# Transposes of the identity in TensorE's waits, and one pair of query and key transposes moved, in a two-layer conditioned transformer

### Which function is being tuned?

```python
# layer 0: LayerNorm, GELU;  layer 1: RMSNorm, rotary positions, gated SiLU
mod = silu(c) @ w_ada + b_ada                      # layer 1: c @ ada_w.T + ada_b
shift_msa, scale_msa, gate_msa, shift_mlp, scale_mlp, gate_mlp = split(mod, 6)
h = norm(x) * (1.0 + scale_msa) + shift_msa
q, k, v = heads(h @ w_qkv)                         # layer 1: q, k = rope(rmsnorm(q)), rope(rmsnorm(k))
attn = softmax(einsum('bhqd,bhkd->bhqk', q, k) * scale)
o = einsum('bhqk,bhkd->bhqd', attn, v) @ w_proj + b_proj
x = x + gate_msa * o
h2 = norm(x) * (1.0 + scale_mlp) + shift_mlp
m = gelu(h2 @ w_fc1 + b_fc1) @ w_fc2 + b_fc2       # layer 1: (silu(h2 @ w1.T) * (h2 @ w3.T)) @ w2.T
x = x + gate_mlp * m
```

### What was edited?

A new step `occupy` makes TensorE wait until the last read of a PSUM bank is over and then issue a number of 128x128 transposes of the identity into that bank; nobody reads what they write. There are 82 of them: 13 ahead of the first product, 14, 12 and 10 in the three tails, 12 in the two attention loops (three at each of four places), 14 ahead of the first `qT` transposes of layer 1, and 7 ahead of a pair of maxima of its head group 1. Besides, at one place in layer 1's attention loop (layer 1, group 0, key tile 2) the `qT` transposes of group 2 are issued behind `values` and `sums` instead of ahead of them.

```diff
+    def settled(self, pe, bank):
+        if bank in self.read:
+            earlier, last = self.read[bank]
+            pe.wait_ge(*earlier.at(last))
...
             s = [product[0], update[0], product[1], stats[0], update[1], product[2], apply[0], stats[1], update[2], turn[0],
                  product[3], apply[1], stats[2], turn[1], update[3], apply[2], turn[2], rows[0], rows[1], outs[0], stats[3],
-                 outs[1], apply[3], rows[2], turn[3], outs[2]]
+                 ("occupy", 3, b), outs[1], apply[3], ("occupy", 2, b + 1), rows[2], ("occupy", 2, b), turn[3], outs[2],
+                 ("occupy", 5, b + 1)]
         else:
             s = [*product, update[0], update[1], stats[0], update[2], stats[1], rows[0], update[3], apply[0], rows[1],
-                 outs[0], stats[2], turn[0], apply[1], outs[1], stats[3], turn[1], apply[2], apply[3],
-                 rows[2], turn[2], turn[3], outs[2]]
+                 outs[0], stats[2], ("occupy", 3, b), turn[0], apply[1], outs[1], stats[3],
+                 ("occupy", 6 if stage == 0 else 2, b + 1), turn[1], apply[2], apply[3],
+                 rows[2], turn[2], ("occupy", 1, b), turn[3], outs[2], ("occupy", 4, b + 1)]
...
-          ("split", ("qk", 0, 0), "dve", "dve", "pool"), ("mod_out", 0, SCALE_MSA, 7), ("turn", 0, 3)]
+          ("split", ("qk", 0, 0), "dve", "dve", "pool"), ("mod_out", 0, SCALE_MSA, 7), ("turn", 0, 3), ("occupy", 13, 4)]
...
-            s += [q(0), k(0), ("stack", l, 0), ("rms", 1, 1), ("square", 1, 2), v(0), maximum(0, 0), v(1), ("rms", 1, 2),
+            s += [("occupy", 14, 4), q(0), k(0), ("stack", l, 0), ("rms", 1, 1), ("square", 1, 2), v(0), maximum(0, 0), v(1), ("rms", 1, 2),
...
-                  ("rope", 1, 3), maximum(1, 1)]
+                  ("rope", 1, 3), ("occupy", 7, O_BANK), maximum(1, 1)]
...
-                s += [("scores", l, g, kt, h) for h in range(GH)] + ahead[:3]
+                early = 1 if (l, g, kt) == (1, 0, 2) else 3
+                s += [("scores", l, g, kt, h) for h in range(GH)] + ahead[:early]
+                if (g, kt) in ((0, 0), (0, 1)):
+                    s += [("occupy", 3, S_BANK)]
                 if kt or g:
                     s += [("values", *before), ("sums", *before)]
-                s += ahead[3:]
+                s += ahead[early:]
...
+                elif kind == "occupy":
+                    n, b = step[1:]
+                    banks.settled(pe, b)
+                    for _ in range(n):
+                        pe.transpose(bank[b][:, 0:P], ident[:], ident[:])
```

More of the change, by code:

```diff
@@ L40 @@
 AROWS = KROWS + 2
+O_BANK, S_BANK = 6, 7
 SCALE = float(HD) ** -0.5
@@ L351, in build_program @@
         bank = [psum[:, i, :] for i in range(8)]
-        O_BANK, S_BANK = 6, 7
         x_in = [signal(f"x{t}_in", 16) for t in range(TT)]
```

### What did one profiled run look like?

One profiled execution on the slowest core, in us unless ns is written; L12 is line 12 of the kernel. 1 busy time (PEld: TensorE's weight loads), 2 busy tenths in 40 slices (PEclk: granted clock), 3 DMA queues, 4 the chain that ended last, 5 costly groups with the idle time before them and its releaser, 6 DMA issues.

```text
span 493.1 us, 6013 instructions; the slowest of 8 cores (489.6 to 493.1 us)
## 1 busy us (share of the span) xinstructions
PE 450.0 (91%) x2204; PEld 294.6 (60%) x2204; DVE 290.6 (59%) x345; ACT 203.7 (41%) x332; POOL 126.2 (26%) x134
## 2 busy tenths in 40 slices
PE   1779999999998999999989797799999989999996
PEld 0556663333464888888748664334336568888874
DVE  1467835769664964643535868768775467514225
ACT  2361144578416623423364233656573565202000
POOL 5430004023242600200135779731622200000000
PEclk9999998999997999999969988699999899999999
DMA  7839921543416093242052051454822344300002
GB/s 212 286 123 252 208 69 54 129 110 109 171 35 222 13 286 96 75 171 85 1 191 86 0 128 29 102 120 125 186 87 86 113 143 142 115 0 1 0 0 86
DMA packets 30759, 54.87 MB, mean 111 GB/s; under 512 B 3637, under 2 KB 4917, under 8 KB 30730
## 3 DMA queue, kind: packets, MB, share of 16 engines
q1 hardware_dynamic: 29722, 54.40, 38.2%
q10 hardware_dynamic: 1008, 0.08, 0.1%
HBM read 40.71 MB, written 1.05 MB: 85 GB/s over the span
## 4 chain that ended last, share of the span: by engine, by line
PE 64%; issue 14%; DVE 7%; POOL 4%; ACT 4%; DMA 3%; POOLq 2%; SPq 1%; DVEq 1%; ACTq 0%
PE psum L605 10%; PE psum L606 9%; PE psum L607 9%; PE psum L740 6%; PE psum L748 6%; PE psum L730 5%; PE psum L712 4%; DMA raw<-in_qk 3%; PE psum L618 3%; PE psum L619 3%; PE psum L620 3%; POOL sinv L1132 2%; DVE row_max L1066 2%; ACT probs L918 2%; POOLq L1131 1%
## 5 line engine op out<-in xcount | busy, mean ns | idle before, releaser
L1066 DVE TENSOR_REDUCE row_max<-psum 128x2 f32<-128x1024 f32 x64 | 75.0, 1214 | 21.2 <-PE psum L712 21.2
L918 ACT ACTIVATE probs<-psum 128x512 f32<-128x512 f32 x128 | 66.3, 604 | 38.3 <-PE psum L730 38.0
L605 PE MATMUL psum<-h_high,w_high 128*128 128x512 f32 (+1 forms) x184 | 73.9, 402 | 7.4 <-DVE h_low L1042 7.4
L606 PE MATMUL psum<-h_low,w_high 128*128 128x512 f32 (+1 forms) x184 | 72.5, 394 | 0.0
L607 PE MATMUL psum<-h_high,w_low 128*128 128x512 f32 (+1 forms) x184 | 72.5, 394 | 0.0
L605 PEld LDWEIGHTS psum<-h_high,w_high 128*128 128x128 f32 (+1 forms) x184 | 34.7, 189 | 20.2 <-issue 10.6
L618 PE MATMUL psum<-stacks,qk 128*128 128x512 f32 (+1 forms) x108 | 42.4, 392 | 0.2 <-DVE stacks L461 0.2
L620 PE MATMUL psum<-stacks,qk 128*128 128x512 f32 (+1 forms) x108 | 42.1, 389 | 0.0
L619 PE MATMUL psum<-stacks,qk 128*128 128x512 f32 (+1 forms) x108 | 42.1, 389 | 0.0
L730 PE MATMUL psum<-stacks 98*128 98x512 f32 x128 | 41.5, 443 | 0.5 <-DVE row_max L1066 0.2
L461 DVE TENSOR_TENSOR w_low<-raw,w_high 128x2048 fp32r<-128x2048 f32 (+2 forms) x16 | 38.1, 2384 | 3.4 <-ACT w_high L449 2.9
(11 more groups left out here) (131 smaller groups left out, 732.9 us busy)
## 6 DMA issues: line engine op xcount, KB each, us to landing
raw<-in_mod SPq DMA_DIRECT2D x12, 1024.0 KB, 6.2
stacks<-qk SPq DMA_DIRECT2D x96, 128.0 KB, 2.4
raw<-in_a SPq DMA_DIRECT2D x6, 1024.0 KB, 6.2
raw<-in_down SPq DMA_DIRECT2D x6, 1024.0 KB, 7.0
raw<-in_qk SPq DMA_DIRECT2D x4, 1024.0 KB, 12.7
raw<-in_v SPq DMA_DIRECT2D x2, 1024.0 KB, 8.1
raw<-in_proj SPq DMA_DIRECT2D x2, 1024.0 KB, 8.0
raw<-in_g SPq DMA_DIRECT2D x2, 1024.0 KB, 5.3
```

What stands on the lines that cost most here:

```text
L605: pe.matmul(target, sh, mh, start=(i == 0), stop=False)
L606: pe.matmul(target, sh, ml, start=False, stop=False)
L918: act.activation(probs[:, kt % 2, h, :], bank[b], ACT.Exp, scale=SCALE).then_inc(*exped.post((l, g, kt, h)))
L1066: dve.tensor_reduce(row_max[:, g % 2, heads, qt], psum[:, b:b + 2, :], AX.X, ALU.max).then_inc(*max_read.post((l, g, qt, pair)))
```

### How fast was the old version?

| | |
|---|---|
| time, median of 3 | 494.65 us |
| the profiled execution's own time | 494.88 us |
| its span on the slowest core (2) | 493.1 us |
| spans of the eight cores | 489.6 to 493.1 us |
| TensorE busy | 450.0 us (91%) |
| VectorE, ScalarE, GpSimd busy | 290.6, 203.7, 126.2 us |
| mean granted TensorE clock, core 2 | 0.962 |
| mean granted clock, the cores | 0.955 to 0.976 |
| TensorE's share of the chain that ended last | 64% |

### Did it help?

New time over old: 0.9895, so faster.

The changed kernel took 489.88 us (489.38 to 490.6, four runs), the kernel before 495.12 us (494.54 to 496.95, four runs): a ratio of 0.9895 with a 95% interval of 0.987 to 0.992, or 5.24 us less. Run once more beside its kernel before (494.95 us), it took 489.22 us, a ratio of 0.9892 (0.9852 to 0.9932). Seven of the later kernels ran on two chips on which every kernel, the one before too, was some 2% slower with a lower clock in the dense stages; each is compared with the kernel before on its own chip, on the first of the two by medians without an interval. A ratio with an interval leaves out the executions in which one die was slowed, so that it can differ by half a microsecond from the difference of the medians.

The account below looks back on a forecast made before the run. TensorE was taken to set the pace where full-width matmuls follow low-clock stretches. Gains by place made 10 us if the clock held everywhere; half was counted, less up to 1.7 us loop cost, giving 489.7 us, range 485.5 to 495.6 us.

Parts of the forecast that it names:

- The mechanism: In TensorE's waits: transposes fill them, so the clock falls later or not at all; 10 us if held everywhere, half counted.
- The term for the second tail and what follows: Second tail and behind it: 10 matmuls in the low window where a full one holds 24; 3 us gained.
- The first and third tail: First and third tail, where part of the gain ends in waits for split activations: 1.5 and 0.5 us gained.
- The start's 1.5 us: Ahead of the first product: 13 transposes take 3.5 us of a 4.49 us wait; 1.5 us if the clock is up.
- the twelve transposes of the two attention loops: In the attention loops: a cost of up to 12 x 0.14 = 1.7 us where there is no wait.
- The term behind its first query transposes: Layer 1: 14 transposes fit a 3.62 us wait ahead of its first query transposes; 1.5 us gained behind it.
- The 1 us for the stretch at about 310 us: At 310 us: 1 us gained, since VectorE is busy there for 3.82 of 5 us.
- The moved pair: The moved pair lets values and sums run in a wait of 2.37 us: 1 us gained.
- tails and start: The start's 1.5 us, the second tail's 3 us, and the first and third tails' 1.5 and 0.5 us.

Follow-up runs that it names:

- the first comparison: The changed kernel, with all 82 transposes and the moved pair, against the kernel before: 489.88 us against 495.12 us, a ratio of 0.9895.

### Why was the prediction right, and where its terms were off?

**The mechanism held.** I had said that the transposes would keep TensorE's clock from falling in its waits, and counted on 5 us; measured were 5.2 and 5.7 us. The main cause is the clock, which the transposes kept at full speed through waits in which it had fallen: the time at 0.50 went from a mean of 35.8 us per core to 17.3, and layer 0's attention loop, the stage in which the length varies least, from 59.7 to 58.5 us. With the 82 transposes alone, the pair left in place, the kernel took 0.9894 of the kernel before (5.3 us of 504.3 us less, interval 0.9824 to 0.9965) with 18.8 us at 0.50; with the moved pair alone it took 0.9968 (1.6 us less) with 34.0 us at 0.50. The columns that the transposes move are what does it. Ordinary matmuls of the identity in their place gave 0.9903 and 9.8 us at 0.50; the same matmuls with one column in place of 128, at the same places and nearly the same length, gave 1.014 and 41.6 us.

**The term for the second tail and what follows was 3 us; it measured 1.2 at most.** I read it from core 2, where the low stretch lasted 10.2 us; on five of the eight cores it lasted 3.4 us. The slowest core's trace shows its own bad luck in where the clock falls. Even the 1.2 us, one execution against one, is not firm: that stage took 36.95 us before and 35.71 after, but on the slower chips 36.1 to 36.7 us without transposes in it and 36.0 to 36.6 with them. The first and third tail were put at 2 us and gave 0.8.

**The start's 1.5 us did not come.** I had let 13 transposes, at 0.27 us each, fill 3.5 us of the wait and raise the clock ahead of the first product. The stretch from the first product to the first scores became 0.2 us longer, and its first matmul takes 0.77 us, the low clock's length, on seven of eight cores, as it did on all eight before. There are two ways to this. On four cores of the changed kernel, core 2 among them, the clock was already full when the transposes came; they then took 1.58 us, not 3.5, left 4.2 to 5.3 us of wait, and the clock fell in it. On three the transposes ran at the low clock for 2.98 us and had not raised it when the product came. Core 2, then core 4:

```profile
20.82 1.58 PE L668 MATMUL psum<-ident 128*128 128x128 f32 x13
26.71 0.77 PE L616 MATMUL psum<-h_high,w_high 128*128 128x512 f32 x1 [4.31 <-DVE h_low L1061]
```

```profile
22.86 2.98 PE L668 MATMUL psum<-ident 128*128 128x128 f32 x13
27.58 0.77 PE L616 MATMUL psum<-h_high,w_high 128*128 128x512 f32 x1 [1.74 <-DVE h_low L1061]
```

Yet transposes can raise the clock. With the pair left in place the same 13 were followed by a first matmul of 0.47 us, the full clock's length, on five of eight cores in one execution, here core 4:

```profile
23.79 2.98 PE L668 MATMUL psum<-ident 128*128 128x128 f32 x13
28.98 0.47 PE L616 MATMUL psum<-h_high,w_high 128*128 128x512 f32 x1 [2.21 <-DVE h_low L1061]
```

Over the four traces of kernels with these 13 transposes it is so on 8 of 32 cores, and on none of 40 in the five without any filler there. With ordinary matmuls in their place it is so on five of eight, all those on which they began at the low clock:

```profile
21.29 5.03 PE L668 MATMUL psum<-ident 128*128 128x128 f32 x26
28.26 0.47 PE L616 MATMUL psum<-h_high,w_high 128*128 128x512 f32 x1 [1.94 <-DVE h_low L1061]
```

Those took 4.07 to 5.03 us against 2.5 to 3.0, so kind and duration changed together, and why they did better than the transposes (10 of 17 low starts raised before the product, two of which fell again) stays open. The Trainium skill's page "TensorE: Matmul & The Clock Gate", section "Part 4: PE-mode transpose", says that a transpose does not count as busy for the clock the way a matmul does. The runs bear that out in part at most: transposes did raise a low clock here, and they kept a full one, as six of them took layer 0's loop from 59.7 to 58.5 us on every core.

**Layer 0's attention loop stood on the wrong side of the sum.** I had the twelve transposes of the two attention loops as a cost of up to 1.7 us. Layer 0's loop had a low stretch at 76 to 80 us, on all eight cores, which was not in my rows. With only those twelve added, that loop took 58.51 us against 59.72 before, and the low stretch was on no core; 1.2 us gained. Layer 1's loop took 65.60 us against 65.91, so the six there cost nothing that shows.

**Layer 1.** The term behind its first query transposes was 1.5 us, measured 1.4 in the first comparison; kernels without the 14 transposes there took 21.8 to 22.4 us for that stage on the slower chips, against 21.0 to 21.3 with them, so that it may have been as little as 0.6. The 1 us for the stretch at about 310 us did not come from the clock: it still falls ahead of the first scores on every core, in spite of the seven transposes there, and without those seven and the start's thirteen the kernel took 0.9903 of before, the whole change 0.9892. The moved pair was put at 1 us; layer 1's attention loop was 1.3 us shorter with it, and alone it took 1.6 us off the time (interval 0 to 3.2).

**So the sum was 10 us, halved to 5, and the stages give 5.8.** The halving was right in size but not in its parts, and that the forecast came out within half a microsecond is in part luck: tails and start, put at 6.5 us, gave 1.8, under a third, and layer 0's loop, with the wrong sign in the sum, made up for it with 1.2.

### What carries over to other kernels?

Where TensorE waits a microsecond or so between dense stages, read the granted clock behind the wait on all cores, and ask whether the next stage is paced by TensorE; filling the wait with columns that nobody reads can be worth more than it costs, if it is shorter than the wait. Size the filler by its length at the full clock: the start's 13 transposes took 1.58 us where the clock was up, half of what they took where it was low, and left a wait long enough for it to fall. What fills the wait must move columns: one-column matmuls kept TensorE busy and made this kernel 1.4% slower. Judge each place by its own stage's length over all cores, because the total also moves with where the clock happens to fall.

### What did the runs show of the hardware?

The clock fell under a TensorE that had no idle time: with one-column matmuls between the small products and the transposes of the second tail it was at 0.50 for the whole of the second 5 us. Nor did one-column work raise it: at the start 26 one-column matmuls ran for 5.54 us at the low clock on five cores, and the product right behind them took 0.76 to 0.78 us on each.

At the start the row for the granted clock says 1.00 (core 2 of the kernel before, 27 to 30 us) while matmuls take 0.63 us, the length they have at 0.50 elsewhere; until the clock's first recorded change, the durations are to be believed. The Trainium skill's page "TensorE: Matmul & The Clock Gate", section "Seeing it yourself", warns that the recorded clock can be unreliable and is to be checked another way, which these durations bear out.

On the slower chips the clock had a third level in the dense hidden layer. A window of core 2 with only the moved pair, and then the same for the changed kernel run again:

```profile
166.00:171.00 5.00, 5.00 (x21) 4.15 (x20) 4.92 (x4) 1.52 (x4) 3.62 (x2) 0.81 0.00 0
```

```profile
166.00:171.00 5.00, 5.00 (x24) 4.14 (x23) 4.85 (x7) 2.54 (x3) 0.08 (x1) 1.00 0.62 157
```

21 matmuls instead of 24 in 5 us, and 95.2 us for that stage instead of 90.2. It went by dies: with the transposes alone, on the first of the two slower chips, the stage took 92.3 to 92.4 us on cores 0 to 3 and 97.2 to 97.5 on cores 4 to 7. The same section of that page tells of a limit on peak current that takes a whole die to 13/16 of the clock under dense matmuls on three or more cores; 13/16 is 0.8125, which the 0.81 agrees with. With all eight cores at work too, layer 0's hidden layer took 90.2 us in the first comparison and where the whole was run again, and its windows there show 1.00.
